# Where u0 of the next tile is written, and the order of its transpose and u1's

### What does this kernel compute?

```python
def ffn(x, w):   return jnp.einsum('bsi,oi->bso', x, jnp.sign(w))
def attn(x, ...):                       # no mask, linear attention
    Q, K, V = phi(x @ Wq.T + bq), phi(x @ Wk.T + bk), x @ Wv.T + bv   # split in heads
    KV  = jnp.einsum('bhnd,bhne->bhde', K, V)
    out = jnp.einsum('bhnd,bhde->bhne', Q, KV)
    out = out / (jnp.einsum('bhnd,bhd->bhn', Q, K.sum(axis=2))[..., None] + 1e-6)
    return out @ Wo.T + bo

# x: (32, 2048, 1024) f32
x = x + 0.5 * ffn(_layernorm(x), w)
x = x + attn(_layernorm(x))
x = x + 0.5 * ffn(_layernorm(x), w)
```

### What was edited?

DVE writes `u0` of tile i+3 right behind the residual of tile i+2, instead of behind the second half of K's bias. On the SyncE queue the transpose of `u0` is issued ahead of that of `u1`. Buffers, waits and amounts of work are the same.

```diff
@@ SyncE
             for i in SLOTS:
-                f = i + LF
-                if NS <= f < NT:
+                f, a = i + LF, i + LX
+
+                def u1_t():
                     normed(e, f)
                     e.wait_ge(tQ, 8 * (f // 4 - 1))
                     e.dma_start(out=u1fm[:, (f // 4) % 2, f % 4, :, :], in_=u1[:, :],
                                 transpose=True).then_inc(dU1T[f % 8], 16)
-                a = i + LX
+
                 if NS <= a < NT:
                     e.wait_ge(vU0, a - NS + 1)
                     e.wait_ge(tF, a)
                     e.dma_start(out=u0fm[:, :, :], in_=u0[:, :], transpose=True).then_inc(dU0T, 16)
+                if NS <= f < NT:
+                    u1_t()
@@ VectorE
                 if hasF:
                     resid1(f)
+                if NS <= a < NT:
+                    norm0(a)
                 if hasN and hasF:
                     mult_attn(v, n, 1)
@@
                 if NS <= i < NT:
                     k_half(i, 1)
-                if NS <= a < NT:
-                    norm0(a)
                 if NS <= i < NT:
                     phi_k(v, i)
```

### Where does the old version spend its time?

The page is one execution under the profiler, slowest core; times in us unless marked ns, Lnnn a source line. Parts: engine busy times, 40 slices in busy tenths (PEclk is TensorE's granted clock), DMA queues, the critical chain, the costliest instruction groups (busy, mean ns, idle before and its releaser), DMA issues.

```text
span 1456.9 us, 25279 instructions; the slowest of 8 cores (1452.9 to 1456.9 us)
## 1 busy us (share of the span) xinstructions
PE 1412.1 (97%) x7808; PEld 632.0 (43%) x7808; DVE 1050.8 (72%) x1690; ACT 605.6 (42%) x1127; POOL 78.9 (5%) x154
## 2 busy tenths in 40 slices
PE   5998999999899999999999999999999999999998
PEld 2443444444344444444444444444444444434443
DVE  3854667677777777877777777777777776578885
ACT  4642323344443443443433433443433433345652
POOL 1000011000000000000000000000000000000000
PEclk9999999999999999999999999999999999999999
DMA  8952656435355545544555645554755646235674
GB/s 244 186 156 66 126 121 141 107 104 143 92 123 141 140 122 137 145 118 137 142 119 138 148 123 129 141 135 124 156 107 137 157 98 137 88 109 175 174 178 119
DMA packets 228817, 195.92 MB, mean 134 GB/s; under 512 B 190480, under 2 KB 190480, under 8 KB 228688
## 3 DMA queue, kind: packets, MB, share of 16 engines
q1 hardware_dynamic: 206592, 121.67, 37.3%
q0 software_dynamic: 22096, 72.63, 17.6%
HBM read 89.40 MB, written 67.11 MB: 107 GB/s over the span
## 4 chain that ended last, share of the span: by engine, by line
PE 88%; DVE 4%; issue 3%; DMA 2%; ACT 2%; SPq 0%; DVEq 0%; ACTq 0%
PE pC L688 29%; PE pB L688 28%; PE pA L688 14%; PE pA L861 13%; PE pB L709 2%; PE pKV L759 1%; DMA u0fm<-u 1%; DMA xy<-x 1%; DVE st L302 1%; DVE st L303 1%; PE pA L709 1%; DVE xy L389 0%; ACT ek L584 0%; DVE xy L505 0%; ACT rd L532 0%
## 5 line engine op out<-in xcount | busy, mean ns | idle before, releaser
L527 ACT ACTIVATE ln<-mv,epsc 128x1 f32<-128x1 f32 x192 | 56.2, 293 | 526.9 <-DVE mv L306 526.9
L861 PE MATMUL pA<-u1fm,wq 128*128 128x512 bf16 x1024 | 233.6, 381 | 2.8 <-DVE xy L389 2.8
L688 PE MATMUL pC<-wv,u1fm 128*128 128x512 bf16 x1024 | 231.5, 379 | 1.1 <-ACT rd L532 1.1
L688 PE MATMUL pB<-wo,att 128*128 128x512 bf16 x1024 | 231.6, 379 | 0.0
L688 PE MATMUL pC<-sw,u2fm 128*128 128x512 bf16 x1008 | 227.8, 379 | 2.2 <-DMA u2fm<-u 2.2
L688 PE MATMUL pA<-sw,u0fm 128*128 128x512 bf16 x896 | 210.3, 379 | 7.8 <-DMA u0fm<-u 4.4
L688 PE MATMUL pB<-wk,u1fm 128*128 128x512 bf16 x944 | 213.4, 379 | 3.7 <-ACT rd L532 3.7
L505 DVE TENSOR_TENSOR xy<-pB,xy 128x1024 f32<-128x1024 f32 x64 | 78.4, 1225 | 116.0 <-PE pB L688 115.9
L861 PEld LDWEIGHTS pA<-u1fm,wq 128*128 128x128 bf16 x1024 | 99.9, 98 | 125.0 <-issue 6.5
L688 PEld LDWEIGHTS pB<-wo,att 128*128 128x128 bf16 x1024 | 99.0, 98 | 123.6 <-issue 6.5
L688 PEld LDWEIGHTS pC<-wv,u1fm 128*128 128x128 bf16 x1024 | 99.7, 98 | 121.3 <-issue 2.0
(11 more groups left out here) (139 smaller groups left out, 1359.9 us busy)
## 6 DMA issues: line engine op xcount, KB each, us to landing
xy<-y1scr POOLq DMA_DIRECT2D x64, 512.0 KB, 4.0
out<-xy SPq DMA_DIRECT2D x64, 512.0 KB, 2.9
xy<-x SPq DMA_DIRECT2D x63, 512.0 KB, 3.8
y1scr<-xy POOLq DMA_DIRECT2D x56, 512.0 KB, 4.0
att<-wfT SPq DMA_DIRECT2D x8, 512.0 KB, 13.3
y1scr<-xy SPq DMA_DIRECT2D x7, 512.0 KB, 18.5
wk<-wkT POOLq DMA_DIRECT2D x1, 2048.0 KB, 19.6
wv<-wvT POOLq DMA_DIRECT2D x1, 2048.0 KB, 33.4
```

The costliest lines, as they stand in the source:

```text
L527: e.activation(tmp, var, AF.Ln, bias=epsc[:, :]).then_inc(sC, 1)
L688: mm = e.matmul(dst, lhs(c), w_sb[:, c, h * 512:(h + 1) * 512], start=(c == 0), stop=(c == 7))
L861: mm = e.matmul(pA[:, k, :], wq[:, kc, c * P:(c + 1) * P], u1fm[:, g % 2, :, kc, :], start=(kc == 0), stop=(kc == 7))
```

### How long did it take before?

| | |
|---|---|
| time, median of 3 runs | 1458.34 us (lowest 1458.1) |
| the profiled execution's own time | 1458.43 us |
| its span on the slowest core; all cores | 1456.9 us; 1452.9 to 1456.9 us |
| PE busy | 1412.1 us, 97% |
| DVE busy | 1050.8 us, 72% |
| ACT busy | 605.6 us, 42% |
| share of PE on the chain that ended last | 88% |
| granted TensorE clock, mean of each core | 0.997 to 0.999 |

### What did the forecast say?

PE was taken to bound the kernel, starving only in the run-up between 125 and 350 us. 1458.3 - 4.1 + 3.5 + 3.8 + 0.3 = 1461.8 us; predicted 1461.5 us, range 1456 to 1465.5 us.

### What happened to the run time?

Run time stayed within half a per cent, up by 0.31%.

With the change the kernel takes 1463.23 us (median; 1458.34 us before). The ratio is 1.0031, with a 95% interval of 1.0021 to 1.0042: 3 to 6 us slower, a small but clear loss. One of the nine timed runs of each kernel (1542.5 us before, 1489.6 us after) showed a lower clock on the cores of one die and is left out of the ratio.

What follows compares the result with a forecast made beforehand.

Steps and rivals of the forecast that it cites:

- the gain: Run-up slots: u0fm lands about 3 us sooner, its three waits go (the third not wholly); 4.1 us less.
- The loss in the slots without attention: Chain from residual to Q's last phi grows about 0.75 us, slack 0.26 us; seven slots lose about 0.5 us: 3.5 us.
- The loss in the five slots that already waited: Slots where PE already waits for Q's last phi lose the full 0.75 us each: 3.8 us.
- The full slots: DVE's 2.38 us idle before the second residual absorbs the shift; 0.3 us allowed for two later KV-state slots.
- The strongest way to the other side: Delay absorbed along the chain to Q's last phi, only the three removed waits count: 1454.5 us; no separate chance given.

Runs made afterwards that it cites:

- DVE's half alone: Against the kernel before: DVE writes u0 directly behind the residual, SyncE queue keeps its old order (u1's transpose first); 1467.78 us, ratio 1.0053.

### Why was the prediction right?

It said a small loss, 1461.5 us in a range of 1456 to 1465.5; measured were 1463.23 us. Direction, mechanism and places were right; it did not see one cost of 1.5 us. Part of the closeness is luck: the gain was put 1.1 us too high and one loss 1.4 us too high, and the two nearly cancel.

The work runs in slots, one new tile of 128 tokens in each. Slots 6 to 15 have no attention yet; in slot 16 DVE also forms the first KV state; slots 17 to 20 have attention but no output projection; from slot 24 on a slot is full. A slot's length is the distance from one start of the first-layer product (`sw` by `u0fm` into `pA`) to the next. DMA transposes turn the normalised `u0` and `u1` into `u0fm` and `u1fm`.

**The main cause.** The write of u0 (0.81 us on DVE) was moved out of a place where DVE idled anyway, behind K's bias while ACT took K's exponential, to a place ahead of everything that leads to the last phi of Q; the first-layer product of the next slot waits for that phi, since both use `pA`. DVE's idle time before K's phi grew from 0.63 to 1.35 us, and PE's five waits for Q's phi from 3.3 to 7.2 us. With u0 put back behind K's bias in slots 16 to 20 alone, the kernel took 1458.38 us instead of 1463.23. With the order of the transposes alone changed it took 1456.92 us, so the queue has no part in the loss; with only DVE's move it took 1467.78 us.

**The gain, predicted 4.1 us, was 3.0.** The prediction counted nearly all of the slowest core's three waits for `u0fm` (4.4 us), and that core has the longest. On a typical core slots 6 and 7 went from 13.2 and 13.5 to 12.1 and 12.5 us (2.0 us), and about 1.0 us of waits for the transpose went in slots 8 to 15 (115.4 us in sum, against 8 x 14.29 us plus 0.1 us). The new order of the transposes alone brought slots 6 and 7 to 12.6 and 12.95 us; the last 0.5 us in each needs the earlier write.

**The loss in the slots without attention, predicted 3.5 us (seven at 0.5), was 2.1 us (eight at 0.26).** The prediction took the time by which the product could start later without loss, its slack, as 0.26 us, and that was right. The growth of the chain from the residual to Q's last phi was not 0.75 but 0.52 us. The write itself takes the next instruction's start back by 0.72 us; but before, the statistics came straight behind the residual, on whose result they wait, and started 1.33 us after its start, while an instruction that needs nothing of it starts after 1.14 us. The write fills these 0.19 us. The Trainium skill, "VectorE: DVE Perf Modes", section "The DRAIN you can't avoid", reports a chain of copies for which a semaphore between instructions "costs nothing extra"; here an instruction that waits for the one just ahead starts 0.19 us later than one that does not, and the measurement decides.

**The loss in the five slots that already waited, predicted 3.8 us, was 4.0 us**: 15.85, 15.54, 15.46, 15.46 and 15.46 us became 16.54, 16.53, 16.28, 16.18 and 16.25 us on the cores whose clock did not fall. The statistics do not stand straight behind the residual in these slots (in slot 16 the forming of the KV state is between them, in slots 17 to 20 the attention multiply), so there is no gap to fill. On core 3 the way from the start of the residual to the start of Q's last phi grew by 0.71 us in slots 16 and 18, the write's full 0.72 us. In slot 17 it grew by 0.99 us, because DVE also idled 0.52 instead of 0.17 us behind the statistics; what it waited for there is not shown. Writing only half of u0's columns brought the five slots from 81.8 to 80.3 us and the slots without attention from 14.55 back to 14.3 us, so the price goes with the length of the write.

**The full slots, predicted 0.3 us, cost 0.55 us.** Slots 33 and 49, each right behind one in which DVE forms a later KV state, took 22.0 instead of 21.75 us; all the others absorbed the shift, as the 2.4 us that DVE idles before the second residual promised. The gap shows as a wait of the attention's first matmul on the last residual; slot 33 in the timeline of core 6:

```profile
611.30 0.37 PE L712 MATMUL pB<-att,zrep 64*64 64x512 bf16 x1 [0.21 <-DVE xy L524]
```

**What was missing: the clock, 1.5 us.** PE's wait at the end of slot 16 grew from 1.4 to 2.1 us. After it the granted clock fell to 0.50 for some 3.4 us on four of eight cores of the profile, and their slot 17 took 18.0 instead of 16.5 us. With u0 put back behind K's bias in slot 16 alone, that wait was 1.4 us, slot 17 took 16.53 us on all eight cores and the kernel 1461.33 us: of the 1.9 us given back 0.7 are the shorter wait, the rest the clock. The time is that of the slowest core, so it pays the full price although half the cores are spared: in each of eight timed runs of the change the slowest core was one with a mean clock of 0.995 or 0.996, even in the one where a single core was that low. The Trainium skill, "TensorE: Matmul & The Clock Gate", Part 1, says that the window of the monitor behind the clock is free-running and does not reset when the kernel starts. One wait of 2.1 us being followed by a fall on core 6 and by none on core 3 agrees with that; that it is the reason is not shown.

The sum by what was measured: -3.0 + 2.1 + 4.0 + 0.55 + 1.5 = +5.15 us, against +4.9 us of the medians. It is no check to a tenth of a microsecond: it holds for a typical core, and between the slowest cores of the two profiles (5.8 us apart) these slots make 3.0 us, a later start of slot 6 1.4 us, and one more fall of the clock, 10 us before the end, 1.4 us.

**The strongest way to the other side** was that the delay would be absorbed along the chain and only the removed waits count, 1454.5 us. It was absorbed in no slot from 8 to 20, beyond the 0.26 us of slack in slots 8 to 15. But the gain was to be had by itself: with u0 written early only up to slot 7, and its transpose ahead of u1's everywhere, the kernel took 1454.44 us, against 1459.27 us for the kernel before on that chip. Of that difference some 3 us are the waits; some 1.5 us more come from a fall of the clock near the end of the kernel that fewer cores had in the profile, and why they were fewer stays open.

### What carries over to other kernels?

An instruction that runs while its engine waits for another one costs nothing; moved ahead of the chain that the bottleneck waits for, it costs about its full start-to-start time in every slot without slack (here 0.72 us). So before hoisting work, find the engine's idle time around its old place and measure the slack of each kind of slot; ramp and full slots differ, and a condition on the slot can take the gain without the loss. On a kernel whose time is that of the slowest of many cores, look also at what the longest wait of the bottleneck becomes: here 0.7 us more (2.1 instead of 1.4 us) brought a fall of the clock that cost 1.5 us, more than the wait itself, and a single core that has it sets the time.

### What did the runs show of the hardware?

- After a PE wait of 1.4 us (the kernel before and the runs with u0 late in slot 16) or 1.8 us (half of u0) at the end of slot 16, the granted clock fell in slot 17 on no core. After 2.1 us it fell on four of eight cores with the change and on five of eight with DVE's half alone, and took 1.5 to 1.6 us each time. A wait for a DMA can have the same sequel: on one core of the latter run a wait of 2.1 us for the transpose, at the end of slot 6, was followed by a fall too, and slot 7 took 15.7 instead of 14.0 us.
- On DVE, an instruction that waits for the one just ahead of it started 1.33 us after the start of a 1.22 us residual; one that does not started after 1.14 us. A 128x1024 normalisation of 0.81 us takes the next instruction's start back by 0.72 us, one of 128x512 (0.54 us) by 0.46 us: half the columns are not half the time.
